# Three small loads moved behind x, and one transpose step moved ahead of W

### What is the reference?

```python
def gn(v):                                    # 32 groups of 8 channels, over the whole image
    return (v - mean(v)) / sqrt(var(v) + eps)

def layer0(x, gamma):                         # p: channels x 16384 pixels
    m = softmax(p @ p.T, axis=-1)             # 256 x 256
    return gamma * (p.T @ m) + x              # back in NHWC

def layer1(x, w1, b1, w2, b2):
    cov = centred_covariance(crop_48x48(x))   # 256 x 256
    y = mean(newton_schulz_sqrt(cov, 5), -1)  # 256 values
    y = relu(conv3x3(y, w1) + b1)             # 1 x 1 input: only the centre taps count
    return sigmoid(conv3x3(y, w2) + b2) * x

x = x + layer0(gn(x), gamma)
x = x + layer1(gn(x), w1, b1, w2, b2)
```

### Which lines change?

The loads of b1, b2 and gamma move from SyncE's queue, after the eighth x load, to ScalarE's queue, after ScalarE's last split of x. The stage "max", which held two T steps after the product with Q, is divided: its first step ("max") goes ahead of the wait for W, into bank COL; the second ("max2") stays, in bank G0. The twelve unused products before the wait for W become four, into X0, and the four before the wait for Q go. The second crop unit, which writes COL, now waits for VectorE's half of the third T step.

```diff
--- before.py
+++ after.py
@@ -71,7 +71,7 @@
 TP_BANKS = ("TP0", "TP1")
 GRAM_BANKS, COV_BANKS = TP_BANKS + ("G0", "G1"), TP_BANKS + ("ROW",)
 ROOT_BANKS = TP_BANKS + ("ROW", "MAT")
-CHAIN = [("asm", "RRRRRR", GRAM_BANKS), ("rank", "RRTT", GRAM_BANKS), ("max", "TT", GRAM_BANKS),
+CHAIN = [("asm", "RRRRRR", GRAM_BANKS), ("rank", "RRTT", GRAM_BANKS), ("max", "T", ("COL",)), ("max2", "T", ("G0",)),
          ("c1", "E", TP_BANKS), ("c2", "S", TP_BANKS), ("c3", "E", TP_BANKS), ("c6", "S", TP_BANKS), ("c8", "S", TP_BANKS),
          ("c10", "S", TP_BANKS), ("crop", "EES", TP_BANKS), ("sums", "S", TP_BANKS), ("cov", "E", TP_BANKS), ("casm", "EE", COV_BANKS), ("norm", "SE", ROOT_BANKS)]
 CHAIN += [(f"n{i}", "SE", ROOT_BANKS) for i in range(6)] + [(f"v{i}", "SE", ROOT_BANKS) for i in range(4)]
@@ -113,7 +113,7 @@
 
 BANK_OF, BANK_BEFORE = banks_of(CHAIN)
 
-LAST_R, LAST_T = (max(i for stage in ("asm", "rank", "max") for _, k, i in STEPS[stage] if k == kind) for kind in "RT")
+LAST_R, LAST_T = (max(i for stage in ("asm", "rank", "max", "max2") for _, k, i in STEPS[stage] if k == kind) for kind in "RT")
 EARLY_PAIRS = (T_PAIRS + CROP_PAIRS)[:EARLY]
 LATE_PAIRS = (T_PAIRS + CROP_PAIRS)[EARLY:] + STAGED_PAIRS
 
@@ -313,12 +313,6 @@
         def _(sp):
             for i, (t0, n) in enumerate(LOADS):
                 sp.dma_start(xs[:, t0:t0 + n, :], x_rows[:, t0:t0 + n, :]).then_inc(x_in[i], 16)
-                if i == 7:
-                    sp.dma_start(b1c[:, :], b1.rearrange("(k p) -> p k", p=P),
-                                 allow_slow_non_contiguous=True).then_inc(small_in, 16)
-                    sp.dma_start(b2c[:, :], b2.rearrange("(k p) -> p k", p=P),
-                                 allow_slow_non_contiguous=True).then_inc(small_in, 16)
-                    sp.dma_start(gam[:, :], gamma.rearrange("(a n) -> a n", a=1).broadcast_to([P, 1])).then_inc(small_in, 16)
             for gr in KEPT:
                 t0 = GROUP_ORDER[gr] * AG
                 sp.wait_ge(l_done, gr + 1)
@@ -422,6 +416,11 @@
                 if gr >= HL and gr not in KEPT:
                     act.wait_ge(gram_read, ring_before(gr) + 1)
                 copy(half_of(gr)[:, :, 0:C], group_x(gr)).then_inc(h_done, 1)
+            act.dma_start(b1c[:, :], b1.rearrange("(k p) -> p k", p=P),
+                          allow_slow_non_contiguous=True).then_inc(small_in, 16)
+            act.dma_start(b2c[:, :], b2.rearrange("(k p) -> p k", p=P),
+                          allow_slow_non_contiguous=True).then_inc(small_in, 16)
+            act.dma_start(gam[:, :], gamma.rearrange("(a n) -> a n", a=1).broadcast_to([P, 1])).then_inc(small_in, 16)
             act.wait_ge(e["psum_done"], 1)
             copy(accp[:, 0:2 * C], ROW[:, :]).then_inc(e["psum_read"], 1)
             act.wait_ge(e["gram"], 1)
@@ -438,6 +437,7 @@
             last.then_inc(e["den"], 1)
             fill("rank")
             fill("max")
+            fill("max2")
 
             act.wait_ge(e["nb1"], 1)
             for i, unit in enumerate(UNITS):
@@ -653,6 +653,7 @@
             for k in range(KB):
                 last = tt(Q[:, k, :], halves[k][:, 0:C], Wm[:, k, :], ALU.mult)
             last.then_inc(e["Q"], 1)
+            fill("max")
             dve.wait_ge(e["rows"], 1)
             v.reduce_sum(gst1[:, 0, :], groups(ROW[:, C:2 * C]), AX.X)
             for last in row_to_column(mwcol, ROW[:, 0:C]):
@@ -671,7 +672,7 @@
             stt(out=groups(bz_row[:, :]), in0=groups(ROW[:, 0:C]), scalar=-1.0, in1=spread(ymean), op0=ALU.mult, op1=ALU.subtract)
             link(tt(c0[:, :], ymean, mean, ALU.add))
 
-            fill("max")
+            fill("max2")
             dve.wait_ge(r_done, len(RING_PAIRS))
 
             for i, unit in enumerate(UNITS):
@@ -966,7 +967,8 @@
             fill("asm")
             row_from_diagonal("dgr0", MAT[:, 0:C], "r0row")
             fill("rank")
-            unused_products(COL[:, 0:C], 12)
+            fill("max")
+            unused_products(X0[:, 0:C], 4)
             pe.wait_ge(e["W"], 1)
             pe.wait_ge(e["Sc"], 1)
             mat([ps[:, 0:C] for ps in halves], Sc, Wm)[1].then_inc(e["SW"], 1)
@@ -1006,14 +1008,14 @@
                 return last
 
             pe.wait_ge(e["wsp"], 1)
-            unused_products(COL[:, 0:C], 4)
             pe.wait_ge(e["Q"], 1)
 
             row_of(MAT[:, 0:C], lambda k: onesf[:, :], lambda k: Q[:, k, :]).then_inc(e["qrow"], 1)
-            fill("max")
+            fill("max2")
             pe.wait_ge(turned_kept, 16 * KEEP)
             pe.wait_ge(r_copied, len(RING_PAIRS))
             crop_unit(0)
+            pe.wait_ge(lT_done, 3)
             crop_unit(1)
 
             pe.wait_ge(e["ve1"], 1)
```

### Where does the old version spend its time?

One profiled execution on the slowest core, in us unless ns is written; L12 is line 12 of the kernel. 1 busy time (PEld: TensorE's weight loads), 2 busy tenths in 40 slices (PEclk: granted clock), 3 DMA queues, 4 the chain that ended last, 5 costly groups with the idle time before them and its releaser, 6 DMA issues.

```text
span 214.7 us, 3728 instructions; the slowest of 8 cores (212.7 to 214.7 us)
## 1 busy us (share of the span) xinstructions
PE 197.6 (92%) x1502; PEld 141.7 (66%) x1502; DVE 160.9 (75%) x280; ACT 94.9 (44%) x130; POOL 40.3 (19%) x48
## 2 busy tenths in 40 slices
PE   2788997899999978999998999999999999999993
PEld 2333433344344866764466888899988888888882
DVE  4469768999993897799578665577498999955552
ACT  3345545737741395478783776677351000000000
POOL 3000000000000012100000100000049999993000
PEclk9999999999999999999999999999999999999999
DMA  6999599999999991205659389899965999999975
GB/s 171 257 324 308 182 340 311 339 320 336 251 198 159 226 197 24 64 15 101 119 96 210 66 163 170 166 175 209 157 137 218 372 327 340 347 350 343 355 273 217
DMA packets 63057, 47.96 MB, mean 223 GB/s; under 512 B 55872, under 2 KB 56384, under 8 KB 61376
## 3 DMA queue, kind: packets, MB, share of 16 engines
q1 hardware_dynamic: 61168, 40.90, 76.1%
q10 hardware_dynamic: 1872, 6.82, 9.2%
HBM read 17.30 MB, written 16.78 MB: 159 GB/s over the span
## 4 chain that ended last, share of the span: by engine, by line
PE 57%; DVE 6%; ACT 1%; issue 1%; DVEq 0%
PE TP L865 16%; PE G L865 8%; PE ROW L865 7%; PE X L865 4%; PE G L882 3%; PE MAT L865 3%; PE COL L890 2%; PE X L882 2%; PE G L1004 2%; PE COL L985 2%; PE X L985 2%; PE G L1005 1%; PE MAT L985 1%; PE ROW L896 1%; PE ROW L993 1%; ACT work L436 1%
## 5 line engine op out<-in xcount | busy, mean ns | idle before, releaser
L943 PE MATMUL G<-parts 128*128 128x512 f16 x96 | 36.9, 385 | 2.9 <-DVE parts L575 2.6
L575 DVE TENSOR_TENSOR parts<-xs,parts 128x1024 f16<-128x1024 f32 x24 | 28.6, 1221 | 10.4 <-ACT parts L394 10.4
L394 ACT ACTIVATE parts<-xs 128x1024 f16<-128x1024 f32 x24 | 24.3, 1051 | 22.3 <-DMA xs<-in_x 22.3
L944 PE MATMUL G<-parts 128*128 128x384 f16 x96 | 31.5, 328 | 0.0
L394 ACT ACTIVATE kept<-xs 128x1024 f16<-128x1024 f32 x26 | 26.9, 1048 | 4.8 <-DMA xs<-in_x 4.8
L523 DVE TENSOR_TENSOR kept<-xs,kept 128x1024 f16<-128x1024 f32 x18 | 22.0, 1224 | 9.2 <-ACT kept L394 9.1
L388 POOL TENSOR_TENSOR xs<-xs,rest 128x512 f32<-128x512 f32 x14 | 17.9, 1276 | 28.2 <-DVE wf L806 28.2
L943 PEld LDWEIGHTS G<-parts 128*128 128x128 f16 x96 | 9.4, 98 | 19.2 <-DVE parts L575 6.1
L865 PE MATMUL TP<-wsp,xs 128*128 128x256 f16 x180 | 21.9, 272 | 0.0
L865 PEld LDWEIGHTS TP<-wsp,xs 128*128 128x128 f16 x180 | 17.6, 100 | 3.2 <-issue 0.4
L865 PE MATMUL G<-wf,xs 128*128 128x256 f16 x156 | 18.2, 273 | 0.0
(11 more groups left out here) (232 smaller groups left out, 328.2 us busy)
## 6 DMA issues: line engine op xcount, KB each, us to landing
xs<-in_x SPq DMA_DIRECT2D x13, 1024.0 KB, 22.5
out<-xs SPq DMA_DIRECT2D x18, 512.0 KB, 7.4
out<-xs ACTq DMA_DIRECT2D x13, 512.0 KB, 7.6
xs<-in_x SPq DMA_DIRECT2D x6, 512.0 KB, 9.1
out<-xs SPq DMA_DIRECT2D x2, 256.0 KB, 2.8
xs<-kept SPq DMA_TRANSPOSE x26, 4.6
kept<-in_L_conv_w SPq DMA_DIRECT2D x16, 16.0 KB, 1.8
kept<-in_L_conv_w SPq DMA_DIRECT2D x1, 256.0 KB, 2.7
```

Source lines behind the costliest of these rows:

```text
L394: copy = lambda o, i: nc.scalar.activation(o, i, ACT.Copy)
L575: tt(half_of(gr)[:, :, C:2 * C], x_g, half_of(gr)[:, :, 0:C], ALU.subtract).then_inc(l_done, 1)
L943: mm(G0[:, :], h[:, 0:P], h, **io)
L944: last = mm(G1[:, 0:3 * P], h[:, P:C], h[:, P:2 * C], **io)
```

### How long did it take before?

| what | value |
|---|---|
| time, median of 3 runs | 216.23 us (215.89 to 216.35) |
| the profiled execution's own time | 216.76 us |
| its span on the slowest core | 214.7 us (all cores: 212.7 to 214.7) |
| granted TensorE clock | 1.0 in all 40 slices of the span |
| TensorE matmul busy | 197.6 us (92%) |
| VectorE busy | 160.9 us (75%) |
| ScalarE busy | 94.9 us (44%) |
| chain that ended last | TensorE 57%, VectorE 6%, ScalarE 1% of the span |
| ScalarE's wait for the channel sums, after its last split | 7.0 us |
| VectorE's wait for the end of the gram | 3.7 us |

### What was predicted before the run?

The prediction took TensorE to bound the path, through the gram up to about 70 us and nearly always on the chain behind W; 1.9 + 0.9 = 2.8 us off 216.23 gave 213.4 us, range 212.3 to 215.3 us.

### Faster or slower?

Change in run time: -0.98%.

The kernel takes 214.05 us (median of four), against 216.06 us for the kernel before in the same runs: a ratio of 0.9902, 95% interval 0.9875 to 0.9929, so 2.1 us less (1.5 to 2.7). One of the four executions, 236.25 us with two cores at a clock of 0.87, counts in that median but is left out of the ratio. The profiled execution took 213.8 us with a span of 211.8 us on the slowest core (core 0; before it was core 6 with 214.7 us).

What follows compares the result with a forecast made beforehand.

Steps and rivals of the forecast that it cites:

- The hole: In the middle of the x loads, 2.66 us of DMA transfer time missing, put down to the three small loads there.
- The load term: Before the gram's end, TensorE recovers its 1.42 us wait and part of 0.58 us: 1.9 us, range 1.4 to 2.6.
- The serial term: Behind W, four unused products (0.44 us) and half of the eight transposes (0.43 us) go: 0.87 us less.
- The step ahead of W: Third transpose step, replacing unused work while TensorE waits for W: free, its VectorE half falling into VectorE's wait.
- The sum: Whole kernel: 1.9 us before the gram's end plus 0.9 us behind W, 2.8 us less in all.
- The last phase: End of the kernel: stores start earlier by the same 2.8 us, so this phase shifts as a whole.
- The way to the other side: Small loads land after VectorE wants gamma, W comes over 3 us late: 217.0 us; slower given 0.06.

### Why was the prediction right?

**Main cause.** The three small loads, 640 single elements of 4 bytes, stood among the x loads, and while they ran, x lacked 2.8 us of transfer time on the slowest core and 0.9 us on the least disturbed one (a DMA share of 0.72 and 0.91 from 20 to 30 us); moved behind x, they run when x has landed. With this move alone the kernel went from 215.21 to 213.75 us, ratio 0.9917 (0.9882 to 0.9951), by which they gave 1.8 (1.05 to 2.5) of the 2.1 us of the whole change (216.06 to 214.05 us). The DMA share of 24 to 26 us went from 0.28 to 0.99 on the slowest core, and TensorE, which was busy for 27.5 to 29.8 of the 30 us from 30 to 60 us on the eight cores before, is busy for all 30 on each core after:

```profile
core 6: us, PE busy (x) PEld busy (x) DVE busy (x) ACT busy (x) POOL busy (x), PEclk, DMA share, GB/s
20.00:30.00 10.00, 9.96 (x63) 4.40 (x61) 8.63 (x8) 4.57 (x5) 0.00 (x0) 1.00 0.72 256
30.00:60.00 30.00, 27.51 (x161) 12.17 (x159) 27.13 (x25) 18.76 (x19) 0.00 (x0) 1.00 1.03 305
```

```profile
core 0: us, PE busy (x) PEld busy (x) DVE busy (x) ACT busy (x) POOL busy (x), PEclk, DMA share, GB/s
20.00:30.00 10.00, 9.20 (x60) 4.10 (x58) 8.01 (x7) 5.38 (x6) 0.00 (x0) 1.00 1.00 339
30.00:60.00 30.00, 30.00 (x177) 13.92 (x176) 30.00 (x28) 19.05 (x20) 0.00 (x0) 1.00 1.02 297
```

These are the slowest cores, before (core 6) and after (core 0). The gram ends at 70.14 us on the first and at 67.82 us on the second. One pair of profiles is a weak measure of that: on the median core the gram ended at 69.07 us before and at 67.67 us in another profile with the loads among x, against 67.37 us after the change and 66.67 us with the loads alone moved.

**The hole was put down to the small loads: right.** It goes when they alone are moved, comes back on all eight cores when they alone are put back (DMA share 0.71 to 0.89 of 20 to 30 us), and comes back on half the cores when they are issued in the same stretch from ScalarE's queue. The profile's page shows 688 packets moving from SyncE's queue (61168 to 60480) to ScalarE's (1872 to 2560), for 640 elements. For b1 and b2, 512 of the elements, this agrees with the Trainium skill, "DMA: Bandwidth & Descriptors", section "Rules for kernel authors", by which a transfer whose last dimension is not contiguous becomes one descriptor per element. That the single elements are what costs the time, and not merely three more loads, is argued and not shown: by an estimate 2.5 KB are less than 0.01 us at the 340 GB/s of x, but no run loaded the same values in long runs. Another queue did not bring the gain back: from ScalarE's queue in the middle of x the time was 214.53 us, ratio 0.9969 (0.9948 to 0.9990), against 0.9902 (0.9875 to 0.9929) with the loads behind x. The Trainium skill, "DMA: Bandwidth & Descriptors", section "Issuing engines are not separate DMA queues", says that DMAs of different issuing engines run on the same 16 DMA engines and interleave; that run agrees, with landing times of 12.3, 18.6 and 23.2 us for 1, 1 and 0.5 KB on its slowest core, while the DMA share there was 0.78 to 0.85 between 24 and 40 us.

**The load term, forecast at 1.9 us: right in size, with a weak step inside it.** Alone it measured 1.8 us (1.05 to 2.5). It was built from two waits of TensorE on one core, 1.42 us behind the hole and part of 0.58 us between 40 and 46 us; that core's whole loss from 30 to 60 us was 2.49 us. The step that failed there is that the 0.58 us between 40 and 46 us would come back only in part, since VectorE was full: TensorE became busy for all 6.00 us. On the other side the slowest core after the change has a wait of 0.80 us near 29 us. And one core's waits are no measure of the others: in the two profiles with the loads on SyncE's queue among x, TensorE loses between nothing and 3.3 us from 30 to 60 us, by core, and the slowest core sets the time.

**The serial term, forecast at 0.87 us: right in the trace, not settled in the time.** From the making of W to the first crop unit every core takes 5.79 us instead of 6.67 us, 0.88 us less: four unused products of 0.44 us in all and four transposes of 0.43 us are gone. The step ahead of W was free, as forecast: TensorE still idles for 1.29 us before W (0.86 us before), and its VectorE half lies between the product Q and the rows. The clock granted to TensorE there stayed at 1.00. With these steps alone the kernel measured 214.49 us against 215.21 us, ratio 0.9975 (0.9952 to 0.9999): 0.5 us, with 0.0 to 1.0 in the interval.

**The sum, forecast at 2.8 us, came out at 2.1 us (1.5 to 2.7).** The time of 214.05 us lies in the range, but above the likeliest value of 213.4 us. The two parts measured apart add up to 2.3 us; the steps, at 0.5 us, are the part that came in lower, by less than their interval. Where 0.3 us of theirs should go, no trace shows: behind the first crop unit the path to the last addition is 123.06 to 123.10 us long with and without them. That stays open. The last phase was forecast to shift as a whole, and in the pair of slowest cores it nearly did: the last addition came 3.16 us earlier and the end of the span 2.9 us.

**The way to the other side did not come about.** It was that the loads on ScalarE's queue land after VectorE wants gamma for W. They land 2.3 to 5.6 us after their issue at 57 to 58 us, gamma at about 63.8 us, and VectorE uses it at 78.76 us.

### What carries over to other kernels?

A dip of the DMA share in the middle of a long load is worth as much attention as a busy engine: look there for element-wise loads, however few bytes they have, and place them where the stream they would disturb has ended, at a time that still leaves slack before their first use. Another queue alone did not help here while that stream ran. On a program of several cores, read the same window on every core, since the same small loads cost between 0 and 3.3 us of TensorE's time here and the slowest core is the time.

### What did the runs show of the hardware?

The time of the single-element packets does not show in the profile's share by queue. SyncE's queue lost 688 packets and has a share of 77.2% of the span after the change and 76.1% before, ScalarE's gained them and went from 9.2% to 9.3%, while the hole that goes with them was 2.66 us of transfer time on the slowest core (2 x (0.38 + 0.72 + 0.23), from its windows of 22 to 28 us), more than 1% of the span. It is seen only as a low DMA share, in windows. And the same loads that took 12 to 23 us to land beside x, from ScalarE's queue, landed in 2.3 to 5.6 us behind it, beside the DMA transposes.

The disturbance differs between neighbours. In both profiles with the small loads on SyncE's queue among x, one of each two cores with neighbouring numbers has a DMA share of 0.71 to 0.78 of 20 to 30 us and the other 0.87 to 0.91. The cause is open.
